# Three stacking DMAs per queue instead of six, another order of the early work, and the maxima's DMAs on SyncE's queue

## The edit

Q and K of a stacked block lie beside each other in one tile, so one DMA stacks both: six DMAs for a batch instead of twelve, each with 128 KB instead of 64 KB. For batch 0, SyncE issues three of them and ScalarE the other three. A block waits for the later of its two parts. SyncE, not ScalarE, issues the DMAs of the maxima; for batch 0's second group and for batch 1 they stand behind a stacking. The load of batch 1's first expert comes ahead of the stacking of batch 2. GpSimd begins the weight of batch 2 once VectorE has made the gates, and the weight of batch 3 is in two steps, both ahead of the split of batch 2. VectorE does the rotary steps of batch 2 earlier. The load of `wide` is the first on ScalarE's queue. Some declarations are left out below.

```diff
@@ -45,8 +45,9 @@
 
 K_PARTS = (0, 0, 1, 1, 0, 2)
 Q_PARTS = (0, 1, 0, 1, 2, 0)
+SP_BLOCKS, ACT_BLOCKS = ((0, 1, 4), (0, 1, 2, 3, 4, 5)), (2, 3, 5)
 FILLS = 4 + 8
-DMAS = 2 * len(K_PARTS)
+DMAS = len(K_PARTS)
 ONES_BF = float(np.array(0x3F803F80, np.uint32).view(np.float32))
 PSLOTS = 8
 GROUP = 4
@@ -117,9 +118,9 @@
         hT = sb("hT", [128, S])
         roped = sb("roped", [128, 2, 2, 2, S])
         rest = sb("rest", [128, 2, 2, S])
-        parts = sb("parts", [128, 2, 3, 2, S], BF16)
-        qst = sb("qst", [128, SLOTS, H, S], BF16)
-        kst = sb("kst", [128, SLOTS, H, S], BF16)
+        parts = sb("parts", [128, 2, 2, 3, S], BF16)
+        operands = sb("operands", [128, SLOTS, H, 2, S], BF16)
+        qst, kst = operands[:, :, :, 0], operands[:, :, :, 1]
         val = sb("val", [128, SLOTS, QT, H, HC])
         nmax = sb("nmax", [128, QT, H])
         nrest = sb("nrest", [128, 2, QT, H])
@@ -185,6 +186,7 @@
...
...
@@ -303,17 +305,19 @@
 
         max_rows = slice(3, 3 + 4 * 2 + 1, 4)
 
-        def stack_rows(eng, b, qk, part):
-
-            dst, rows = ((qst, Q_PARTS), (kst, K_PARTS))[qk]
-            for r in range(len(rows)):
-                if rows[r] == part:
-                    eng.dma_start(dst[block_rows(r), b, :, :], parts[:, b % 2, part, qk, :])\
-                        .then_inc(stacked[b], 16)
+        def last_part(r):
+
+            return max(Q_PARTS[r], K_PARTS[r])
+
+        def stack_rows(eng, b, r):
+
+            src = parts[:, b % 2].rearrange("p k c s -> p (k c) s")
+            q, k = Q_PARTS[r], 3 + K_PARTS[r]
+            eng.dma_start(operands[block_rows(r), b], src[:, q:k + 1:k - q]).then_inc(stacked[b], 16)
 
         def slot_words(st, slot):
 
-            return st[:, slot].bitcast(F32).rearrange("p h s -> p (h s)")
+            return st[:, slot].bitcast(F32)
 
         def split_weights(b):
 
@@ -330,13 +334,10 @@
                 sp.dma_start(dst, src).then_inc(ld[name], 16)
 
             def stack(b):
-                for part in range(3):
-                    sp.wait_ge(parts_ready, 3 * b + part + 1)
-                    if part == 0:
-                        sp.wait_ge(blank[b], 2)
-                    stack_rows(nc.sync, b, 0, part)
-                    if b > 0:
-                        stack_rows(nc.sync, b, 1, part)
+                sp.wait_ge(blank[b], 2)
+                for r in SP_BLOCKS[min(b, 1)]:
+                    sp.wait_ge(parts_ready, 3 * b + last_part(r) + 1)
+                    stack_rows(nc.sync, b, r)
 
             def load_expert(b, k):
 
@@ -350,6 +351,17 @@
             def store(b):
                 sp.wait_ge(res_ready, b + 1)
                 sp.dma_start(out[b], res[:]).then_inc(stored, 16)
+
+            def stack_maxima(b, g):
+
+                n, (first, heads) = group_number(b, g), groups(b)[g]
+                sp.wait_ge(nmT_ready, n + 1)
+                if b == 0:
+                    src = first_nmT[3 * DIRECT:3 * heads, :]
+                    sp.dma_start(qst[max_rows, 0, first + DIRECT:first + heads, :], src).then_inc(nm_stacked, 16)
+                else:
+                    sp.dma_start(qst[max_rows, b, first:first + heads, :], nmT[0:3 * heads, :])\
+                        .then_inc(nm_stacked, 16)
 
             stack(0)
             sp.wait_ge(stacked[0], 16 * DMAS)
@@ -358,25 +370,32 @@
             load_expert(0, 0)
             load_expert(0, 1)
             sp.dma_start(fb_sb[:], fbias).then_inc(ld["fb"], 16)
+            stack_maxima(0, 0)
             stack(1)
+            stack_maxima(0, 1)
+            load_expert(1, 0)
             stack(2)
-            load_expert(1, 0)
+            stack_maxima(1, 0)
             load_expert(1, 1)
             stack(3)
             store(0)
             for b in range(2, B):
                 load_expert(b, 0)
+                stack_maxima(b, 0)
                 load_expert(b, 1)
                 store(b - 1)
             sp.wait_ge(res_ready, B)
             sp.dma_start(out[B - 1][:, 0], res[:, 0]).then_inc(stored, 16)
             sp.wait_ge(stored, 16 * (B + 1))
 
-        def conditioned_weight(b, step):
+        def weight_products(b, step):
 
             ys = y_sb[:, G * b:G * b + G].unsqueeze(2).to_broadcast([128, G, D])
+            step(nc.gpsimd.tensor_tensor(wtmp[:], cw_sb[:], ys, ALU.mult))
+
+        def weight_sum(b, step):
+
             w = wtmp
-            step(nc.gpsimd.tensor_tensor(w[:], cw_sb[:], ys, ALU.mult))
             step(nc.gpsimd.tensor_tensor(w[:, 0:4], w[:, 0:4], w[:, 4:8], ALU.add))
             if b == 1:
                 nc.gpsimd.wait_ge(parts_ready, 3)
@@ -392,15 +411,15 @@
             step(eng.tensor_tensor(x[:, 0], x[:, 0], x[:, 1], ALU.add))
             if b >= 2:
                 eng.wait_ge(stacked[b - 2], 16 * DMAS)
-            eng.tensor_copy(p[:, 0], x[:, 0]).then_inc(parts_ready, 1)
+            eng.tensor_copy(p[:, :, 0], x[:, 0]).then_inc(parts_ready, 1)
             eng.wait_ge(parts_ready, 3 * b + 1)
-            step(eng.tensor_tensor(rest[:, 0], x[:, 0], p[:, 0], ALU.subtract))
-            eng.tensor_copy(p[:, 1], rest[:, 0]).then_inc(parts_ready, 1)
+            step(eng.tensor_tensor(rest[:, 0], x[:, 0], p[:, :, 0], ALU.subtract))
+            eng.tensor_copy(p[:, :, 1], rest[:, 0]).then_inc(parts_ready, 1)
             eng.wait_ge(parts_ready, 3 * b + 2)
             if b == 1:
                 eng.wait_ge(nparts_ready, 2)
-            step(eng.tensor_tensor(rest[:, 1], rest[:, 0], p[:, 1], ALU.subtract))
-            eng.tensor_copy(p[:, 2], rest[:, 1]).then_inc(parts_ready, 1)
+            step(eng.tensor_tensor(rest[:, 1], rest[:, 0], p[:, :, 1], ALU.subtract))
+            eng.tensor_copy(p[:, :, 2], rest[:, 1]).then_inc(parts_ready, 1)
 
         @block.gpsimd
         def _(pool):
@@ -421,7 +440,8 @@
             pool.wait_ge(wb_ready, 1)
 
             def weight_of(b):
-                conditioned_weight(b, link)
+                weight_products(b, link)
+                weight_sum(b, link)
                 pool.wait_ge(wb_ready, b + 1)
 
             def weight_lo(n, k, w):
@@ -441,7 +461,7 @@
                 pool.wait_ge(parts_ready, 3 * (b + 1))
 
             weight_of(1)
-            pool.wait_ge(wqbf_ready, 1)
+            pool.wait_ge(gates_ready, 1)
             weight_of(2)
             pool.wait_ge(nparts_ready, 1)
             split_ahead(1)
@@ -450,15 +470,18 @@
                 expert_lo(b, 0)
                 if b == 0:
                     expert_lo(0, 1)
+                    weight_products(3, link)
                     pool.wait_ge(x1_lo_ready, 1)
+                    weight_sum(3, link)
+                    pool.wait_ge(wb_ready, 4)
                     split_ahead(AHEAD)
-                    weight_of(3)
                 elif b + AHEAD < B:
                     pool.wait_ge(q_ready, b)
                     split_ahead(b + AHEAD)
                 if b > 0:
                     expert_lo(b, 1)
                 if b == 0:
+                    pool.wait_ge(nparts_ready, group_number(1, 0) + 1)
                     nc.gpsimd.memset(slot_words(qst, B - 1), 0.0).then_inc(blank[B - 1], 1)
                     nc.gpsimd.memset(slot_words(kst, B - 1), ONES_BF).then_inc(blank[B - 1], 1)
 
@@ -489,19 +512,12 @@
                 act.wait_ge(nmax_done, n + 1)
                 at_least(act, nm_stacked, 16 * n)
                 if b == 0:
-                    first = HALF * g + DIRECT
                     act.wait_ge(nm_blank, 1)
                     at_least(act, score_done, HALF * g)
                     nc.scalar.activation(first_nmT[0:rows, :], nmax_bank(b)[0:rows, 0:S], ACT.Copy)\
                         .then_inc(nmT_ready, 1)
-                    act.wait_ge(nmT_ready, n + 1)
-                    nc.scalar.dma_start(qst[max_rows, 0, first:HALF * (g + 1), :], first_nmT[3 * DIRECT:rows, :])\
-                        .then_inc(nm_stacked, 16)
                     return
                 nc.scalar.activation(nmT[0:rows, :], nmax_bank(b)[0:rows, 0:S], ACT.Copy).then_inc(nmT_ready, 1)
-                first, heads = groups(b)[g]
-                act.wait_ge(nmT_ready, n + 1)
-                nc.scalar.dma_start(qst[max_rows, b, first:first + heads, :], nmT[0:rows, :]).then_inc(nm_stacked, 16)
 
             def softmax(b, h):
                 m = H * b + h
@@ -534,15 +550,15 @@
                 gate_hi(b, k)
                 up_hi(k)
 
+            nc.scalar.dma_start(wide_sb[:], wide).then_inc(ld["wide"], 16)
             nc.scalar.dma_start(cw_sb[:, 4:8], cw[:, 4:8]).then_inc(cw_late, 16)
             for name, dst, src in (("cmask", cmask_sb[:], cmask), ("cbias", cbias_sb[:], cbias),
                                    ("sw", sw[:], swapped_w), ("rope", rope_sb[:], rope)):
                 nc.scalar.dma_start(dst, src).then_inc(ld[name], 16)
             nc.scalar.dma_start(xT_sb[:, S:B * S], xT[:, S:B * S]).then_inc(x_late, 16)
             nc.scalar.dma_start(fw_sb[:], fw).then_inc(ld["fw"], 16)
```

(22 more changed lines are left out.)

## The computation

```python
x = x + attn(cond(x, cond_8, weight, mask, bias), Wq, Wk, Wv, Wo)
x = x + ffn(cond2(x, cond_8, skill_gate, skill_up, skill_down, shared_gate, shared_up, shared_down), fw, fbias)

# x (4, 256, 128), cond_8 (4, 8)
def cond(x, y, weight, mask, bias):              # a weight of its own for each batch
    w = einsum('bg,got->bot', y, weight * mask[None])
    return einsum('bnt,bot->bno', x, w) + bias

def attn(x, Wq, Wk, Wv, Wo):                     # 16 heads of 8
    Q, K, V = (split_heads(x @ W) for W in (Wq, Wk, Wv))
    Q, K = rope(Q), rope(K)
    scores = where(causal, Q @ K.T / sqrt(8), -inf)
    return merge_heads(softmax(scores) @ V) @ Wo

def cond2(x, y, ...):                            # top 2 of 8 experts per batch, and a shared one
    w = top_2_of(softmax(y)); w = w / w.sum()
    mlp = lambda g, u, d: (gelu(x @ g) * (x @ u)) @ d       # 128 -> 512 -> 128
    return sum(w[e] * mlp(expert e) for e in top 2) + mlp(shared)

def ffn(x, weight, bias):                        # x per token and weight per channel rounded to 8 bits
    return (x_q @ w_q.T) * x_scale * w_scale.T + bias
```

## The kernel as it stood

| | |
|---|---|
| time, median of 3 (lowest to highest) | 168.01 us (167.56 to 168.38) |
| the profiled execution's own time | 167.67 us |
| span of its profile | 165.6 us |
| mean granted TensorE clock | 0.987 |
| TensorE matmuls busy | 146.3 us, 88% |
| VectorE busy | 115.7 us, 70% |
| ScalarE busy | 81.0 us, 49% |
| GpSimd busy | 60.0 us, 36% |
| batch 1's third parts written by GpSimd (L403) | 34.79 to 35.40 us |
| weight loads of the gate matmuls (L988) waiting for a gelu | 1.7 us in 3 waits |
| two stacking DMAs issued by SyncE (L311, at 35.78 us) | 1.27 us |
| first score that needs the second maxima's DMA | 38.28 us |

### Profiler output for the unedited kernel

The page is one execution under the profiler, slowest core; times in us unless marked ns, Lnnn a source line. Parts: engine busy times, 40 slices in busy tenths (PEclk is TensorE's granted clock), DMA queues, the critical chain, the costliest instruction groups (busy, mean ns, idle before and its releaser), DMA issues.

```text
span 165.6 us, 3841 instructions
## 1 busy us (share of the span) xinstructions
PE 146.3 (88%) x1325; PEld 120.7 (73%) x1325; DVE 115.7 (70%) x461; ACT 81.0 (49%) x166; POOL 60.0 (36%) x52
## 2 busy tenths in 40 slices
PE   7698499997979969999899999988999998999951
PEld 7598487775649959776489986756998874789940
DVE  4689899836699955677899638679992565434373
ACT  0760552956542326877522378754225977532300
POOL 8262671785279992576500031032000500500000
PEclk9999999999999999999999999999999999999995
DMA  4842469232001342503310514000040501000001
GB/s 145 247 167 67 123 209 360 59 101 62 4 0 53 104 131 105 190 2 100 95 33 6 190 43 155 13 22 0 6 166 30 190 4 32 4 0 0 0 0 34
DMA packets 11434, 13.45 MB, mean 81 GB/s; under 512 B 1263, under 2 KB 9495, under 8 KB 11415
## 3 DMA queue, kind: packets, MB, share of 16 engines
q1 hardware_dynamic: 9120, 11.36, 21.5%
q10 hardware_dynamic: 2295, 1.86, 3.3%
HBM read 9.46 MB, written 0.52 MB: 60 GB/s over the span
## 4 chain that ended last, share of the span: by engine, by line
PE 71%; DVE 14%; DMA 4%; ACTq 4%; issue 3%; ACT 2%; SPq 0%; DVEq 0%
PE bank L988 19%; PE bank L1024 13%; PE bank L1113 7%; PE bank L1087 5%; PE bank L1053 5%; PE bank L1093 4%; PE bank L1129 3%; ACTq L311 3%; PE bank L947 2%; DMA cw_sb<-in_cw 2%; DVE negated L716 2%; PE bank L1095 2%; DMA kst<-parts 2%; PE bank L1150 1%; PE bank L937 1%
## 5 line engine op out<-in xcount | busy, mean ns | idle before, releaser
L430 POOL TENSOR_TENSOR w_lo<-expert,w_hi 128x1024 fp32r<-128x1024 f32 x8 | 18.8, 2355 | 62.6 <-ACT w_hi L531 62.6
L485 ACT ACTIVATE gact<-bank 128x256 f32<-128x256 f32 x48 | 18.4, 384 | 37.2 <-PE bank L988 36.2
L988 PE MATMUL bank<-x_hi,w_hi 128*128 128x256 f32 x96 | 31.2, 327 | 1.8 <-ACT gact L485 1.1
L510 ACT ACTIVATE probs<-bank 128x384 f32<-128x384 f32 x64 | 27.6, 495 | 8.3 <-PE bank L1095 8.2
L716 DVE CUSTOM_DVE_ANT_0 negated<-bank,wide_sb 128x128 bf16<-128x128 f32 (+1 forms) x96 | 28.6, 352 | 0.0
L988 PE MATMUL bank<-x_lo,w_hi 128*128 128x256 f32 x96 | 26.7, 285 | 0.2
L988 PE MATMUL bank<-x_hi,w_lo 128*128 128x256 f32 x96 | 26.8, 281 | 0.0
L988 PEld LDWEIGHTS bank<-x_hi,w_hi 128*128 128x128 f32 x96 | 18.1, 189 | 4.0 <-ACT gact L485 1.7
L1053 PE MATMUL bank<-kst,qst 128*128 128x256 bf16 (+1 forms) x128 | 17.9, 247 | 2.3 <-DVE nmax L716 2.2
L1024 PE MATMUL bank<-expert,act_ 128*128 128x128 f32 x128 | 19.6, 276 | 0.0
L701 DVE SCALAR_TENSOR_TENSOR act_<-bank,gate_w,gact 128x256 f32<-128x256 f32 x32 | 15.4, 482 | 5.9 <-ACT gact L485 5.6
(11 more groups left out here) (146 smaller groups left out, 258.1 us busy)
## 6 DMA issues: line engine op xcount, KB each, us to landing
expert<-in_experts SPq DMA_DIRECT2D x8, 768.0 KB, 4.4
qst<-parts SPq DMA_DIRECT2D x24, 64.0 KB
kst<-parts SPq DMA_DIRECT2D x18, 64.0 KB
shared_sb<-in_shared SPq DMA_DIRECT2D x1, 768.0 KB, 5.5
xT_sb<-in_xT ACTq DMA_DIRECT2D x1, 384.0 KB, 8.1
kst<-parts ACTq DMA_DIRECT2D x6, 64.0 KB
out<-res SPq DMA_DIRECT2D x3, 128.0 KB, 2.0
cw_sb<-in_cw ACTq DMA_DIRECT2D x1, 256.0 KB, 3.3
```

The costliest lines, as they stand in the source:

```text
L430: nc.gpsimd.tensor_tensor(w_lo[:, k], w[:, 0:2 * I], w_hi[:, k].bitcast(F32), ALU.subtract)\
L485: nc.scalar.activation(gact[:, u % 2], GATE[:, 0:S], ACT.Gelu_apprx_tanh).then_inc(gelu_ready, 1)
L510: nc.scalar.activation(probs[:, h % PSLOTS], st_bank(b, h)[:, 0:384], ACT.Exp, scale=ISQ).then_inc(exp_ready, 1)
L988: return pe.matmul(dst[:, 0:S], w[:, k, col:col + 128], x[:], start=start, stop=stop)
```

## On the chip

Change in run time: -1.2%.

The changed kernel took 165.78 us (median of 4, 165.29 to 166.41) against 167.93 us before: a ratio of 0.988, with a 95% interval of 0.985 to 0.991. The profiled execution took 165.29 us, its span is 163.5 us. In a second measurement the same kernel took 166.49 against 167.57 us, a ratio of 0.994 (0.992 to 0.997). An execution more than 1.5% above the fastest of its kernel is left out of the ratios.

The account below looks back on a forecast made before the run. It took the waits of TensorE's chain to bound the kernel. Its terms, -1.6 - 1.0 + 1.3 + 1.2 + 0.3 - 1.06 - 1.65, were given as -1.5 us with every cost, -4.3 with none; it took -2.8: 165.2 us, range 163.3 to 167.2.

Parts of the forecast that it names:

- the rotation: Third batch's sine: the new rotary order removes TensorE's wait for it, a gain of 1.0 us.
- the late DMA: Second maxima DMA, behind batch 1's six stackings on SyncE: arrives 1.3 us after TensorE wants it.
- the low part: VectorE's 0.42 us low part of x: if held by GpSimd's early products, it costs 1.2 us.
- the last weight: Last batch's conditioning weight: ready sooner, which removes the 1.06 us before its matmul.
- The first term of the sum, for the start: Start: first fill at most 1.1 us sooner, VectorE's row maxima 2.0 us sooner, cut to 1.6 by the fills.
- ScalarE's issues: Between two gelus: ScalarE no longer spends 0.75 us issuing; 0.55 us gained in each of three batches, 1.65 in sum.
- the load of `wide`: Wide load put first on ScalarE's queue: may cost 0.3 us.
- The way to a slower kernel: Stacking DMAs of twice the elements issue in 1.27 us, not 0.64; time near 170 us; slower at all: chance 0.07.

## Afterwards

### Why the prediction was right, and where its steps were wrong

The forecast was 165.2 us from 168.0, with a range of 163.3 to 167.2; measured were 165.78 us, 2.15 less than the kernel before, and in a second measurement 1.1 less. The direction and the range hold, and so do the terms for the rotation, the late DMA, the low part and the last weight, within a third of a microsecond. The first term of the sum, for the start, failed; that of ScalarE's issues was counted for one batch too many; and one effect was not in the sum. The sum was also added up wrongly: its terms make -2.5 us with every cost and -5.3 without, not -1.5 and -4.3. That the forecast of -2.8 came within 0.7 us of the measured -2.15 is in part luck: the gain at the start and the last issue counted were too large, the costs of the late DMA and of the load of `wide` were too large as well, and these cancel in part.

**The main cause.** The time fell mostly because ScalarE no longer issues the DMAs of the later batches' maxima. Each issue took 0.72 to 0.75 us between two gelus, and TensorE waited for the second gelu. With these issues put back on ScalarE, and nothing else, the kernel took 167.12 us, a ratio of 0.998 (0.995 to 1.001) to the kernel before where the changed kernel has 0.988 (0.985 to 0.991), and the time from the last batch's hidden features (its conditioned input, `hT`) to the end went from 103.88 to 105.17 us; before the change it was 105.24. I had counted 0.55 us for each of three batches; it was 0.60 and 0.63 us in batches 2 and 3, and in batch 1 no gelu stood directly behind the issue.

**The rest of the gains and losses cancel.** The other parts are of much the same size as the main cause, and come in pairs:

- The earlier rotation of batch 2 removes TensorE's wait of 1.02 us for its sine. I had counted 1.0 us; with the maxima of batch 0 kept on ScalarE it is worth 0.95 us. Against it, the second maxima's DMA stands behind six stackings on SyncE: it is issued at 36.26 us, not at 34.20, and TensorE loses 0.98 us. I had counted 1.3. With batch 0's maxima issued by ScalarE the wait is gone and the stage is 0.77 us shorter; the kernel takes 165.10 us, a ratio of 0.985 (0.983 to 0.986), whose interval overlaps that of the changed kernel.
- The last batch's weight is ready before TensorE wants it, which is worth 1.30 us (forecast 1.06). Against it, GpSimd's 1.90 us product runs when VectorE makes the low part of x, whose 0.42 us become 1.66; TensorE loses 1.24 us (forecast 1.2). With the products moved behind the low part the kernel takes 164.53 us, and with the whole weight in its old place 165.36 us, a ratio of 0.987 as against 0.988: this part of the change is worth nothing as it stands, and 0.83 us if the product starts behind the low part, 1.36 us after `x_hi` and not 0.28.

The same hold stood at the start of the kernel before, where VectorE's sum of the gates took 1.65 us beside GpSimd's product of the same form; it takes 0.16 us now that GpSimd waits for the gates. The Trainium skill, page "SBUF — State Buffer", section "Who interferes with whom", says that a VectorE instruction with two inputs in SBUF contends with a GpSimd instruction that reads SBUF, and that the one that comes second is blocked for the whole of the other. By that rule, the low part must end behind the product, and it does: the product runs from 46.66 to 48.56 us and the low part ends at 48.83. Beside the same product the operation that writes `x1T`, with one of its inputs in PSUM, kept its 0.42 us.

**The step that failed: the start.** The sum had 1.6 us for it: the first fill (the first block of scores for the row maxima) was to come up to 1.1 us sooner, since three stacking DMAs on each queue would be issued by 16.6 us, and the row maxima 2.0 us sooner, cut to 1.6 by the fills. The issues did end at 16.84 us. But the fill waits for bytes, not for issues: 0.79 MB moved, mostly at 120 to 195 GB/s, from about 14.4 us almost to the landing, with twelve DMAs as with six. From the first stacking issue to the first fill it took 7.62 us before the change and 7.20, 7.28, 7.58, 7.72, 7.73 and 8.10 us with it; with batch 0's stacking alone cut into twelve again, 7.95 us, and the executions without a fall of the clock took the same (165.61 and 165.73 us against 165.65). The forecast let the fill follow the last issue, where what stood between them (2 us before the change, 3.3 after it) was the rest of the transfer. The gate sum's hold was real and went away, but it had hidden the wait for TensorE's blocks: the row maxima began 0.71 us after the first fill and not 1.49, and then VectorE waited 0.50 us before the sixth of them, because that block stands behind the projections in TensorE's order. From the first fill to the first score it won 0.14 us in the profile of the changed kernel (7.10 to 6.96). The first score (the first block computed again for the exponential) came 0.80 us earlier in one profile and 0.10 in the other; counted from the first stacking issue, 0.56 and 0.03 us.

**The effect that was not in the sum: the clock.** Behind the wait for the low part TensorE's clock falls in some executions. In a profile with the fall, TensorE was busy for 0.74 of 1.8 us and then had a granted clock of 0.53 for 3.5 us, at the 1.2 GHz level; the stage took 1.5 us more. In the kernels with the held low part 19 of 33 executions have the lower mean clock that marks a fall (0.985 or less), and none of 8 without the hold, nor of 26 of the kernel before. The changed kernel took 165.3 us without the fall and 166.2 to 166.4 with it. So the cost of that product is not 1.24 us, but in the mean more; in the second measurement three of four executions had the fall and the ratio is 0.994, where its one execution without the fall (165.65 us) is at 0.989. The place of the fall was seen in two profiles, behind the same wait in both; that it goes with the hold is told by the counts. Why the same wait brings the fall in one execution and not in the next stays open, and so does its size, for the executions with batch 0's stacking in twelve DMAs took 167.14 to 167.84 us with a fall, and those with six 166.46 to 166.93.

The cost that I had put to the load of `wide` (0.3 us) doesn't show: VectorE's first operation on the conditioned weight began at 4.75 to 5.07 us in six of the seven profiles with it in front (5.51 in the seventh), at 5.06 before. The way to a slower kernel, that a DMA of twice the elements takes twice to issue, fell too: SyncE issued those of 128 KB in a median of 0.62 us and those of 64 KB in 0.61.

Left open: what merging the DMAs is worth for batches 1 to 3, for no run undid it there. Nor did a run put back the rotary order or GpSimd's wait for the gates alone; what they are worth is read from the stages of the traces.

### What to carry to other kernels

Before counting the issues of DMAs as the limit, look at the bytes per second of the stretch: where they flow without a break up to the landing, fewer DMAs may win nothing, as here. Before putting work into an idle stretch of GpSimd, look for an operation of VectorE with both inputs in SBUF on the path there, as the low part was here (0.42 us alone, 1.66 beside the product); start the work just behind it. And an issue moved off an engine wins most of its length where something waits right behind it (0.60 to 0.63 of 0.72 to 0.75 us here), but it must not go behind a row of bulk transfers if its consumer comes first.

### What the runs showed that I had not expected

- Half the clock came behind a single wait of 1.3 us, with TensorE busy for 0.74 us of the 1.8 us before the fall in one profile and 0.69 of 1.7 in the other. It lasted 3.5 us in both, at a cost of 1.5 us. By their mean clock, 19 of the 33 executions with that wait had such a fall; with the wait gone (the kernels with the product moved, or the weight put back) none of 8 had one.
- A stacking DMA's issue takes 0.61 us on SyncE with 64 KB and 0.62 us with 128 KB (medians), in spite of twice the elements. Single ones took longer: 1.40 us for ScalarE's first, 1.66 us for one of SyncE's.
- The landing of the same first stacking varied by 0.5 us between two profiles of the same kernel (7.20 and 7.73 us from the first issue to the first fill) and by 0.9 us over six profiles with the same stacking (up to 8.10 us), nearly the whole gain that was looked for there.
